# Attention bias rows: interpolation weights on ScalarE alone, row copies on VectorE alone

**Profile.** How to read it: one execution, slowest core, us unless ns; L and a number is a source line. 1 busy time by engine, 2 the same in 40 slices (tenths; PEclk the granted TensorE clock), 3 DMA queues, 4 the chain that set the end, 5 groups by cost and what they waited for, 6 DMA issues and landing times. The chain is left out here.

```text
span 5772.5 us, 127208 instructions
## 1 busy us (share of the span) xinstructions
PE 4717.7 (82%) x46150; PEld 3681.1 (64%) x46150; DVE 4100.9 (71%) x7785; ACT 3302.4 (57%) x5832; POOL 2907.4 (50%) x2148
## 2 busy tenths in 40 slices
PE   2888878787878787860866867799997999999996
PEld 1655555555656565640534534677775999999996
DVE  5777677676777676767878864999995556666664
ACT  1666666565666665641433423565653777767774
POOL 0535445353545453532435533888885444444475
PEclk9998989898889898975988988899998999999998
DMA  4000000000000000012433422010103000000357
GB/s 149 17 31 16 31 16 26 22 20 28 17 16 21 27 17 31 17 43 78 147 104 113 146 74 85 13 52 35 51 36 119 33 0 0 0 0 0 29 47 156
DMA packets 359131, 268.74 MB, mean 47 GB/s; under 512 B 289443, under 2 KB 290723, under 8 KB 352547
## 3 DMA queue, kind: packets, MB, share of 16 engines
q1 hardware_dynamic: 355264, 258.30, 15.6%
q10 hardware_dynamic: 3424, 4.59, 0.2%
HBM read 156.27 MB, written 67.11 MB: 39 GB/s over the span
## 5 line engine op out<-in xcount | busy, mean ns | idle before, releaser
L527 POOL TENSOR_TENSOR l_probs<-l_probs,l_inv 128x1024 f32<-128x1024 f32 x256 | 492.5, 1929 | 566.1 <-DVE l_inv L937 565.5
L1967 POOL TENSOR_TENSOR l_sum<-l_sum,l_prod 128x1024 f32<-128x1024 f32 x224 | 538.6, 2404 | 111.8 <-ACT l_prod L2064 93.4
L2147 DVE SCALAR_TENSOR_TENSOR l_acc<-l_xpad,l_w,l_acc 128x1024 f32<-128x1024 f32 x448 | 574.5, 1289 | 14.8 <-ACT l_acc L2048 1.3
L606 PEld LDWEIGHTS l_upper<-l_rows_T,l_hats 128*64 128x64 f32 x16384 | 516.6, 142 | 86.8 <-issue 85.0
L773 ACT ACTIVATE l_probs<-l_probs,l_shift 128x256 f32<-128x256 f32 x1024 | 506.8, 496 | 103.4 <-DVE l_shift L922 101.7
L513 POOL TENSOR_TENSOR l_hats<-l_table,l_place 128x256 f32<-128x256 f32 x256 | 180.4, 705 | 765.4 <-PE l_upper L606 393.3
L606 PE MATMUL l_upper<-l_rows_T,l_hats 128*64 128x64 f32 x16384 | 552.1, 228 | 0.1
L590 PE MATMUL l_lower<-l_hats,l_rpe 32*128 32x256 f32 x4096 | 315.4, 424 | 262.6 <-issue 119.9
L517 POOL TENSOR_TENSOR l_hats<-l_table,l_place 128x1024 f32<-128x1024 f32 x256 | 498.8, 1949 | 0.0
L898 DVE TENSOR_SCALAR l_hats<-l_hats 128x1280 f32<-128x1280 f32 x256 | 373.6, 1459 | 168.9 <-ACT l_hats L751 168.9
L922 DVE CUSTOM_DVE_ANT_0 l_probs<-l_lower,l_bias 128x256 f32<-128x256 f32 x1024 | 369.9, 418 | 58.9 <-PE l_lower L621 45.2
(11 more groups left out here) (325 smaller groups left out, 12092.5 us busy)
## 6 DMA issues: line engine op xcount, KB each, us to landing
l_xleft<-l_xt SPq DMA_DIRECT2D x64, 283.5 KB
l_xright<-l_xt SPq DMA_DIRECT2D x64, 283.5 KB
stat_xs<-in_x SPq DMA_DIRECT2D x8, 2048.0 KB, 23.2
l_hats<-in_x SPq DMA_DIRECT2D x8, 2048.0 KB, 7.7
l_xraw<-in_x SPq DMA_DIRECT2D x8, 2048.0 KB, 9.0
after_layer<-l_xraw SPq DMA_DIRECT2D x64, 256.0 KB, 2.0
l_xblk<-after_layer SPq DMA_DIRECT2D x32, 512.0 KB, 5.3
l_xsum<-after_layer SPq DMA_DIRECT2D x32, 512.0 KB, 5.7
```

The costliest lines, as they stand in the source:

```text
L527: pool.tensor_tensor(part, part, inv[:, u, cols].rearrange("c (j o) -> c j o", o=1).to_broadcast([C, 4, KEYS]), ALU.mult).then_inc(scaled_ ...
L606: last = pe.matmul(bank[4 + half][64 * s:64 * s + 64, n * UNITS:(n + 1) * UNITS], xhat(ky)[:, k * W:(k + 1) * W], rows_T[:, ky % 2, k, 64 ...
L1967: pool.tensor_tensor(part33(blk), part33(blk), rows(prod33[:, j % PRODUCTS, :]), ALU.add).then_inc(added33, 1)
L2147: last = dve.scalar_tensor_tensor(acc, src, tap, acc, op0=ALU.mult, op1=ALU.add)
```

**Starting point.**

| what | before |
|---|---|
| median of 3 runs | 5772.04 us |
| profiled execution: its own time, its span | 5774.26 us, 5772.5 us |
| busy share TensorE, VectorE, ScalarE, GpSimd | 82%, 71%, 57%, 50% |
| abs on ScalarE (L751), 128 x 1280, x256 | 1264 ns each |
| negative hat on VectorE (L898), 128 x 1280, x256 | 1459 ns each |
| row copy on ScalarE (L757), 128 x 1024, x256 | 1021 ns each |
| row copy on VectorE (L904), 128 x 1024, x256 | 1215 ns each |
| bias copies of 128 x 512, ScalarE (L764), VectorE (L911) | 0.60 us, 0.68 us each |
| group 1 of image 0, first to last `along_y` (15 steps) | 890.45 to 945.64 us |
| softmax of group 1, from one octet's logits to the next's | 981.92 to 988.51 us |

**Task.**

```python
pos = offset + ref_points(Hk, Wk)[None]                       # 16 x 16 places of keys
attn = jnp.einsum('bcm,bcn->bmn', qf, k) * scale
disp = (qg[None, :, None, :] - pos.reshape(B * G, 1, n, 2)) * 0.5
bias = grid_sample(rpe_b, disp[..., ::-1]).reshape(B * nH, H * W, n)
attn = jax.nn.softmax(attn + bias, axis=2)
```

**Change tried.** ScalarE makes the positive hat, Relu(1 - |d|), behind its own absolute value; VectorE copies all four banks in two instructions. The semaphore of ScalarE's row copies goes. In ScalarE's order the absolute value of row `ky + 2` now stands ahead of the bias copy, and the hat behind it. The hats of the first four rows of group 1 move from VectorE to ScalarE within group 0's softmax. The two signs that are dropped cancel in the product of the y and x weights.

```diff
                     pe.wait_ge(hats_ready, a + 1)
-                    pe.wait_ge(rows_by_dve, a + 1)
-                    pe.wait_ge(rows_by_act, a + 1)
+                    pe.wait_ge(rows_by_dve, a * 2 + 2)
...
-                    pe.wait_ge(rows_by_dve, a + 2)
-                    pe.wait_ge(rows_by_act, a + 2)
+                    pe.wait_ge(rows_by_dve, a * 2 + 4)
...
-                def copy_rows(g, ky):      # ScalarE
-                    a = key_row(b, g, ky)
-                    act.wait_ge(rows_in_psum, a * 2 + 2)
-                    act.activation(strips_T(ky, 2), lower[:, 2:4, :]..., ACT.Copy).then_inc(rows_by_act, 1)
+                def hat(g, ky):            # ScalarE
+                    act.wait_ge(abs_done, key_row(b, g, ky) + 1)
+                    slot = hats[:, ky % SLOTS, :]
+                    act.activation(slot, slot, ACT.Relu, scale=-1.0, bias=one).then_inc(hats_ready, 1)
...
                     if g == 0:
                         distance(0, 0)
+                        hat(0, 0)
                         distance(0, 1)
+                        hat(0, 1)
                     for ky in range(KH):
-                        copy_rows(g, ky)
+                        ahead = ky + 2 < KH and not (g and ky + 2 < SLOTS)
+                        if ahead:
+                            distance(g, ky + 2)
                         if ky:
                             copy_bias(g, ky - 1)
-                        if ky + 2 < KH and not (g and ky + 2 < SLOTS):
-                            distance(g, ky + 2)
+                        if ahead:
+                            hat(g, ky + 2)
...
                         if g == 0 and n % 2 == 0 and 0 <= n // 2 - 3 < SLOTS:
                             distance(1, n // 2 - 3)
+                        if g == 0 and n % 2 and 0 <= n // 2 - 3 < SLOTS:
+                            hat(1, n // 2 - 3)
...
-                def negative_hat(g, ky):   # VectorE
-                    dve.wait_ge(abs_done, key_row(b, g, ky) + 1)
-                    slot = hats[:, ky % SLOTS, :]
-                    dve.tensor_scalar(slot, slot, 1.0, 0.0, ALU.subtract, ALU.min).then_inc(hats_ready, 1)
                 def copy_rows(g, ky):      # VectorE
                     a = key_row(b, g, ky)
-                    dve.wait_ge(rows_in_psum, a * 2 + 1)
-                    dve.tensor_copy(strips_T(ky, 0), lower[:, 0:2, :]...).then_inc(rows_by_dve, 1)
+                    for r in (0, 2):
+                        dve.wait_ge(rows_in_psum, a * 2 + r // 2 + 1)
+                        dve.tensor_copy(strips_T(ky, r), lower[:, r:r + 2, :]...).then_inc(rows_by_dve, 1)
```

More of the change, by code:

```diff
@@ L411, in layer0 @@
         rows_by_dve = mem.sem("rows_by_dve")
-        rows_by_act = mem.sem("rows_by_act")
         bias_in_psum = mem.sem("bias_in_psum")
@@ L751, in distance @@
                     act.activation(slot, slot, ACT.Abs).then_inc(abs_done, 1)
-                def copy_rows(g, ky):
-                    a = key_row(b, g, ky)
-                    act.wait_ge(rows_in_psum, a * 2 + 2)
-                    act.activation(strips_T(ky, 2),
-                                   lower[:, 2:4, :].rearrange("c r (h n i) -> c (r h) n i", h=GROUP_HEADS, i=STRIP // 2), ACT.Copy).then_inc(rows_by_act, 1)
+                def hat(g, ky):
+                    act.wait_ge(abs_done, key_row(b, g, ky) + 1)
+                    slot = hats[:, ky % SLOTS, :]
+                    act.activation(slot, slot, ACT.Relu, scale=-1.0, bias=one).then_inc(hats_ready, 1)
                 def copy_bias(g, ky):
@@ L825, in body @@
                             distance(1, n // 2 - 3)
+                        if g == 0 and n % 2 and 0 <= n // 2 - 3 < SLOTS:
+                            hat(1, n // 2 - 3)
             act.sem_inc(pt_by_act, 1)
-            act.sem_inc(rows_by_act, 1)
             act.sem_inc(bias_by_act, 1)
@@ L892, in sampling_weights @@
                                       ALU.mult).then_inc(samplers_ready, 1)
-                def negative_hat(g, ky):
-                    dve.wait_ge(abs_done, key_row(b, g, ky) + 1)
-                    slot = hats[:, ky % SLOTS, :]
-                    dve.tensor_scalar(slot, slot, 1.0, 0.0, ALU.subtract, ALU.min).then_inc(hats_ready, 1)
                 def copy_rows(g, ky):
                     a = key_row(b, g, ky)
-                    dve.wait_ge(rows_in_psum, a * 2 + 1)
-                    dve.tensor_copy(strips_T(ky, 0),
-                                    lower[:, 0:2, :].rearrange("c r (h n i) -> c (r h) n i", h=GROUP_HEADS, i=STRIP // 2)).then_inc(rows_by_dve, 1)
+                    for r in (0, 2):
+                        dve.wait_ge(rows_in_psum, a * 2 + r // 2 + 1)
+                        dve.tensor_copy(strips_T(ky, r),
+                                        lower[:, r:r + 2, :].rearrange("c r (h n i) -> c (r h) n i", h=GROUP_HEADS, i=STRIP // 2)).then_inc(rows_by_dve, 1)
                 def copy_bias(g, ky):
@@ L976, in body @@
                     if g == 0:
-                        negative_hat(0, 0)
                         sampler_distance(2)
-                        negative_hat(0, 1)
                         sampler_distance(3)
@@ L984, in body @@
                             copy_bias(g, ky - 1)
-                        if ky + 2 < KH and not (g and ky + 2 < SLOTS):
-                            negative_hat(g, ky + 2)
                         if g == 0 and ky == 8:
@@ L1012, in body @@
                             copy(g, (n - 2) // 2, n % 2)
-                        if g == 0 and n % 2 and 0 <= n // 2 - 3 < SLOTS:
-                            negative_hat(1, n // 2 - 3)
                     accumulate(g, OCTS - 1)
                 take_stats(OCTS - 1)
-            dve.sem_inc(rows_by_dve, 1)
+            dve.sem_inc(rows_by_dve, 2)
             dve.sem_inc(bias_by_dve, 1)
```

**Predicted.** No engine is full in the bias stage; afterwards along_y and two VectorE copies make the loop. Minus 3.4, minus 2.3 and plus 2.8 give minus 2.9 us per image, about 22 over 8: 5750 us, likely 5722 to 5787.

**Outcome.** The edit saved 0.67% of the run time.

The changed kernel takes 5731.93 us (median, 5727.14 to 5744.12) against 5772.89 us for the kernel before beside it: 0.9933 of its time, 95% interval 0.9916 to 0.9951, or 41 us less. Its profiled execution took 5727.14 us with a span of 5725.4 us.

What follows compares the result with a forecast made beforehand.

Steps and rivals of the forecast that it cites:

- The sign and the range: Whole kernel: faster by over 0.2% at chance 0.58, within 0.2% 0.22, slower 0.20; likely between 5722 and 5787 us.
- The start: Start of group 0's bias: ScalarE's hat takes half of VectorE's 2.52 us and copies no longer queue behind hats; minus 2.3 us.
- VectorE's order: Group 1's bias before the change: copy, bias copy and hat hold TensorE up every second time; two rows take 7.75 us.
- The pace of a row: Bias row loop after the change: first copy 1.18 us behind along_y, two copies at 1.215, hand-over about 0.05; 3.65 us.
- ScalarE kept up: Bias row loop: ScalarE needs 1.26 + 0.60 + 1.26 = 3.1 us per row, if Relu costs what abs does, and keeps up.
- Eleven rows: Group 0's bias: from 46.4 us, 3.65 each would make 40, sampling work costs some 3 of the gain; minus 3.4 us.
- Group 1's bias: Twelve paced rows gain 2.7 us; three rows with hats ready and later last copies give 2.7 back: no change.
- Group 0's softmax: ScalarE, busy 24.3 of 27.5 us, gets four more hats, over 29, and sets the pace; VectorE's relief is lost: plus 2.8 us.

**Why the prediction was right or wrong.**

The sign and the range held; the size was forecast at 22 us less (the terms, 2.9 us in each of eight images, make 23) and came out at 41.

**Main cause of the measured outcome.** The gain was made in group 0 of each image: its bias and the stage ahead of it (normalisation, queries and the places of the keys) went from 75.28 and 40.85 us to 70.79 and 39.50, means over the eight images, or 5.8 us off every image. It has two parts of like size.

- The row loop: before, VectorE's row copy stood behind a hat that waited for ScalarE's absolute value (168.9 us of such waiting over the layer, none after). Rows 2 to 13 took 46.4 us; they now take 43.2 in the mean. That the wait held them up is shown by an exchange of order alone in the kernel before: with ScalarE's absolute value ahead of its bias copy the wait halved to 84.5 us, these rows took 42.5 us in six images of eight, and the kernel took 5719.86 us. It needed VectorE's second row copy as well: with the hats moved and the copies left split between the engines, ScalarE was busy for 45.96 of the 46.09 us that these rows then took.
- The start: a hat of 2.52 us on VectorE gave way to one of 1.36 us on ScalarE. The stage ahead lost 1.35 us, the first row 1.14, the second 0.4. The order alone left the stage ahead and the first row as they were; the hats alone brought 1.3 us in each.

The rest of the image gives 0.9 us back, which leaves 4.9 us, or 39 over eight images. The prediction named VectorE's order as what held the rows up, and missed that the hat in that order was itself waiting for ScalarE.

**The pace of a row: right.** The prediction said 1.18 us to the copies, two copies at 1.215 and a hand-over, 3.65 us; it was 3.59, since the two copies together took 2.36 us and not 2.43. ScalarE kept up, as forecast; with the row copies split again, so that ScalarE had all four operations, a row took 3.81 us.

**Group 0: right.** Eleven rows were to go from 46.4 to 43 us; they took 43.2 in the mean, 42.6 at full clock, with 3.1 us lost in the one row that has a sampling product on VectorE. The start was to gain 2.3 us; it gained 1.35 in the stage ahead and 1.14 in the first row.

**Group 1's bias: nothing was forecast, it lost 0.8 us per image.** The second row took 4.60 instead of 3.59 us at a lower clock (0.97 over the stage, 1.00 before). With the four hats of group 1's first rows back on VectorE that row was at 3.59 and the stage at 61.2 us at full clock, against 61.4 before: without the clock next to nothing, as forecast, from larger terms than forecast. There the twelve paced rows gained 3.4 us (from 3.88 to 3.59 each), the three rows whose hats lie ready lost 2.1, and the last copies came 1.1 later.

**Group 0's softmax: the sum was near, its reason was half wrong.** The forecast of 2.8 us more, all by ScalarE, stands against 2.2. Its own rows make only 1.8 of it (ScalarE's 24.3 us and four hats at 1.26, against 27.5); the rest was not worked out. At equal clock it is 64.0 against 62.9 us with those four hats back on VectorE, so ScalarE's part is 1.1 us: it filled its idle time in the four octets with hats (26.4 of 27.6 us) and lost 1 us behind them. The other half is a longer low stretch of the clock in four images of eight.

**The step that failed** is the one that left group 1's softmax out of the sum because the diff doesn't touch it. It fell by 2.0 us per image, 16 of the 19 us by which the forecast was short. The granted clock rose from 0.85 to 0.89 there. Windows of that stage in image 2, changed kernel, while TensorE runs at the lower of its two levels (1.2 and 2.4 GHz; the granted clock, third number from the end, is 0.50 there), and after:

```profile
945.82:959.47 13.65, 13.35 (x57) 8.17 (x55) 6.67 (x35) 9.69 (x36) 7.58 (x4) 0.50 0.16 69
959.47:1006.46 46.99, 40.23 (x261) 21.62 (x259) 39.54 (x138) 34.06 (x107) 22.70 (x12) 1.00 0.11 42
```

The same in the kernel before:

```profile
954.53:975.01 20.48, 20.34 (x82) 13.09 (x82) 11.72 (x57) 13.97 (x51) 9.46 (x5) 0.50 0.17 70
975.01:1018.79 43.78, 36.97 (x239) 19.61 (x239) 35.74 (x124) 31.17 (x97) 20.79 (x11) 1.00 0.12 46
```

The eight matmuls of a logits half take 2.08 us at the lower level and 1.13 at the higher. Around the fall TensorE had waited alike in both kernels: 0.96 us for the last bias copy ahead of the first logits, and 0.8 us for VectorE's first sums behind them.

This is not a merit of the change: with TensorE's first rows of group 1 done twice, which puts the stage off by 0.9 us and leaves its code alone, the stage takes 66.3 us again in the mean and the kernel 5752.54. The traces show what goes with it. In the changed kernel the clock falls 3.5 to 4.1 us behind the stage's first logits and is back by 17.7 us in all eight images; before, in the seven longer images, it fell 2.3 to 2.8 us behind them and was back only at 22.8 to 23.3 us. With the first rows done twice it falls as long behind the start of group 1's bias as in the changed kernel (65.7 to 66.3 us in both), but the logits come 0.9 us later, so that it falls 2.8 to 2.9 us behind them in the six images that are longer. Why an earlier fall lasts longer is not shown. The Trainium skill, on the page "TensorE: Matmul & The Clock Gate", section "What's actually happening", says that the number of matmuls at the lower clock at a kernel's start differs between runs of one kernel. No run here bears on a kernel's start; here the same stage differed between images of one execution, 64.4 and 67.2 us with the first rows done twice.

Taken together, the clock gave 2.0 us per image in one softmax and took 1.1 in the other and 1.0 in group 1's bias: nearly nothing in sum, by luck, so the 41 us are about what the bias work is worth, less ScalarE's 1.1. The forecast came short since its 2.8 us for group 0's softmax were 1.1 of ScalarE's work and otherwise, in effect, a loss by the clock, while the clock's gain in the other softmax was not in it.

**What to carry to other kernels.**

Look at what an engine waits for before moving its work: here one absolute value issued ahead of a copy was worth about as much as moving two operations between engines (54 us against 41, with intervals that overlap: 0.9893 to 0.9941 and 0.9916 to 0.9951 of the time before). The two gain in part in different places, the order alone also in group 1's bias (58.4 us for 61.4), the move at the start of group 0; both together were not run. Compare a changed kernel with the old one stage by stage, and beside each stage's length read the granted clock; a stage that no edit touched and that changes with the clock is neither merit nor fault of the change. When an engine is given more work than its idle time holds, look for the cost behind the stretch that got the work: ScalarE, idle for 3.2 of 27.5 us in the four octets, was given four hats of 1.36 us, the octets stayed at 27.6 us, and the octets behind them grew by 1 us.

**What the runs showed of the hardware.**

- A softmax stage of the same code in the same execution took 64.4 or 67.2 us, by TensorE's clock alone (0.89 and 0.85 granted over the stage); 0.9 us more ahead of it changed which of the two most images got. Over the 64 such stages of the eight traces, the clock fell 3.0 to 4.1 us behind the first logits in the 24 that took 64.2 to 65.0 us, and 2.1 to 2.9 us behind them in the 39 that took 66.4 or more; one, with 2.0, took 65.2.
- VectorE's hat on 128 x 1280 floats in SBUF took 0.81 us at the least, 1.52 in the median and 2.52 us at the most in the kernel before; the 2.52 us lay wholly beside GpSimd's subtraction, while copies out of PSUM stayed at 1.21 to 1.23 us beside it. Lying beside it does not fix the length: with ScalarE's order alone exchanged such hats took from 0.88 to 2.52 us. The Trainium skill, on the page "SBUF — State Buffer", section "Who interferes with whom", says that such VectorE operations and GpSimd can lock each other out of a shared pair of ports, and that ScalarE never waits there. The trace agrees, since ScalarE's hat in the changed kernel took 1.35 to 1.37 us wholly beside the same subtraction and 1.35 to 1.39 away from it.
- Delaying a start can cost more than the delay: 1.24 us ahead of the bias made an operation of VectorE take 2.12 instead of 0.84 us and the first row 1.5 us longer.
